# Reordering VectorE's and GpSimd's work within a step of a fused RWKV and SwiGLU block

**Profiler page.** One profiled execution on the slowest core, in us unless ns is written; L12 is line 12 of the kernel. 1 busy time (PEld: TensorE's weight loads), 2 busy tenths in 40 slices (PEclk: granted clock), 3 DMA queues, 4 the chain that ended last, 5 costly groups with the idle time before them and its releaser, 6 DMA issues. The chain is left out here.

```text
span 2635.1 us, 55314 instructions
## 1 busy us (share of the span) xinstructions
PE 2312.5 (88%) x16192; PEld 1527.0 (58%) x16192; DVE 2152.1 (82%) x3368; ACT 1562.8 (59%) x3048; POOL 1252.3 (48%) x1936
## 2 busy tenths in 40 slices
PE   5325999999999999999999999998999999999997
PEld 1313666666566656665666656665666666666654
DVE  7955788888888888888888888888888888888875
ACT  3555656665566656665666666655666666656532
POOL 7623544455445544454455444554455445544431
PEclk9657999999999999999999999999999999999999
DMA  5401000100001000100001000100001000100000
GB/s 156 149 16 37 21 25 17 37 29 27 17 21 41 29 18 25 37 30 26 17 21 41 29 19 21 41 29 19 21 25 42 21 26 22 41 29 17 9 13 12
DMA packets 46476, 84.26 MB, mean 32 GB/s; under 512 B 10928, under 2 KB 10928, under 8 KB 45112
## 3 DMA queue, kind: packets, MB, share of 16 engines
q1 hardware_dynamic: 39200, 80.05, 9.1%
q10 hardware_dynamic: 6944, 0.29, 0.2%
HBM read 63.47 MB, written 16.86 MB: 30 GB/s over the span
## 5 line engine op out<-in xcount | busy, mean ns | idle before, releaser
L1144 PE MATMUL bank<-w_gu,xT 128*128 128x352 f16 x6144 | 949.9, 313 | 12.3 <-issue 11.1
L1144 PEld LDWEIGHTS bank<-w_gu,xT 128*128 128x128 f16 x6144 | 601.9, 98 | 343.5 <-issue 15.7
L1144 PE MATMUL bank<-mixed,w_pr 128*128 128x256 f16 x4608 | 516.9, 274 | 0.0
L1257 PE MATMUL bank<-w_dn,h2T 128*128 128x512 f16 x2112 | 505.2, 395 | 5.8 <-ACT h2T L894 5.8
L1144 PEld LDWEIGHTS bank<-mixed,w_pr 128*128 128x128 f16 x4608 | 452.7, 98 | 58.8
L1257 PEld LDWEIGHTS bank<-w_dn,h2T 128*128 128x128 f16 x2112 | 208.7, 102 | 246.5 <-issue 39.5
L385 POOL TENSOR_SCALAR st<-st 128x1 f32<-128x1 f32 x128 | 80.1, 626 | 474.1 <-DVE st L381 473.9
L284 ACT ACTIVATE mixed<-bank,a_now 128x128 f32<-128x128 f32 x768 | 293.5, 491 | 0.0
L284 ACT ACTIVATE before<-bank,a_before 128x128 f32<-128x128 f32 x768 | 281.8, 468 | 13.3 <-PE bank L261 9.0
L1092 DVE SCALAR_TENSOR_TENSOR h<-bank,sg 128x352 f32<-128x352 f32 x256 | 133.7, 522 | 181.5 <-ACT sg L884 181.0
L862 POOL COPY carry<-num 128x2 f32<-128x2 f32 x64 | 19.1, 298 | 541.0 <-DVE den L1115 541.0
(11 more groups left out here) (120 smaller groups left out, 3573.0 us busy)
## 6 DMA issues: line engine op xcount, KB each, us to landing
xa<-in_L_attn_x_dram SPq DMA_DIRECT2D x64, 256.0 KB, 2.7
x<-in_L_attn_x_dram SPq DMA_DIRECT2D x64, 256.0 KB, 2.8
out_dram<-x SPq DMA_DIRECT2D x64, 256.0 KB, 2.0
tab<-mod_dram SPq DMA_DIRECT2D x8, 1024.0 KB, 4.6
x<-in_L_wmod_dram SPq DMA_DIRECT2D x3, 1024.0 KB, 5.4
mixed<-in_L_wmod_dram SPq DMA_DIRECT2D x3, 1024.0 KB, 6.7
mixed<-in_L_ffn_w_down_dram SPq DMA_DIRECT2D x4, 704.0 KB, 5.8
tab<-mod_dram SPq DMA_DIRECT2D x8, 256.0 KB, 3.1
```

Source lines behind the costliest of these rows:

```text
L1144: last = nc.tensor.matmul(out, left[k][a], right[k][b], start=(k == 0 and i == 0), stop=(k == n - 1 and i == 2))
L1257: last = nc.tensor.matmul(ps_o[:, :], h2T[:, 2 * k + a, :], w_dn[:, b, k, :], start=(k == 0 and i == 0), stop=(k == IC - 1 and i == 2))
```

**Timings so far.**

| | before |
|---|---|
| time, median of 3 runs | 2633.9 us (2633.27 to 2635.56) |
| the profiled execution's own time | 2636.91 us |
| its span | 2635.1 us |
| TensorE (PE) busy | 2312.5 us, 88% |
| VectorE (DVE) busy | 2152.1 us, 82% |
| ScalarE (ACT) busy | 1562.8 us, 59% |
| GpSimd (POOL) busy | 1252.3 us, 48% |
| mean granted TensorE clock | 0.955 |

**Computes.**

```python
h = _layernorm(x) * (1 + ca) + sa
x = x + ga * attn(h)      # k, v, r projections; num/den scan; sigmoid(r) * num/den; Wo; + bo
h = _layernorm(x) * (1 + cb) + sb
x = x + gb * ffn(h)

def ffn(x, w_gate, w_up, w_down):
    gate = fp4_linear(x, w_gate)         # 512 -> 1408
    y = fp4_linear(x, w_up)
    h = silu(gate) * y
    return fp4_linear(h, w_down)         # fp4_linear quantises its input x, too

def step(carry, kv):                     # of the attention
    num, den = carry
    k_t, v_t = kv
    e = exp(time_first + k_t)
    out_t = (num + e * v_t) / (den + e)
    ek = exp(k_t)
    return ((td * num + ek * v_t, td * den + ek), out_t)
```

**Change tried.** Within a step, VectorE's order becomes: the scaled feed-forward output of the tile before (now into a buffer `fin` of its own instead of `tq`), the first gated piece, the first norm's statistics and the mixing sum, the second gated piece, and the first half's quantisation with the attention output in between as before. The residual sum with `fin` moves from the start of the step to just before the fourth gated piece. Steps 1 to 4 of the second half (`q1`) then run without `qx` between them; `qx` 1 and 2 follow, then `q1` 5 to 8, then `qx` 3 and 4, the scan's product, `qx` 5 to 8, and all four scans with the quotient. GpSimd takes the low part of the attention rows before the first norm's factors, and its third low mixing input before the second norm's factors. Its bias sum moves to the end of the step before, behind a wait for VectorE's value in front of the reciprocal. The load of the table rows moves one step earlier to match. ScalarE's and TensorE's programs are not touched.

```diff
--- before.py
+++ after.py
@@ -87,6 +87,7 @@
         xT = sb("xT", [P, 2, KC, P], F16)
 
         tq = sb("tq", [P, HALF], F32)
+        fin = sb("fin", [P, H], F32)
         sq = sb("sq", [P, HALF], BF16)
         sqx = sb("sqx", [P, H], BF16)
         nq = sb("nq", [P, HALF], F16)
@@ -759,14 +760,6 @@
                         if past(later(m, -4)):
                             sp.wait_ge(stored[m[1] % 4], came(sp, later(m, -4), 4))
                         sp.dma_start(x2[:, m[1] % 4, :], tile_of(xt, m)).then_inc(xr_in[m[1] % 4], 16)
-                    if runs(later(g, 1)) and (j + 1) % SEQ == 0:
-
-
-                        if past(g):
-                            sp.wait_ge(o_v, nth(sp, o_v, g, 1))
-                            sp.wait_ge(aff_p, nth(sp, aff_p, g))
-                        sp.dma_start(tab[:, 0:4, :], mod_of(t + (j + 1) // SEQ)[:, 0:4, :].to_broadcast([P, 4, H])
-                                     ).then_inc(tab_in, 16)
                     if runs(g) and j % SEQ == 0:
 
                         if past(o):
@@ -775,6 +768,14 @@
                     if runs(o):
                         sp.wait_ge(fin_v, nth(sp, fin_v, o))
                         sp.dma_start(tile_of(ot, o), x2[:, o[1] % 4, :]).then_inc(stored[o[1] % 4], 16)
+                    n = later(g, 1)
+                    if runs(later(g, 2)) and (j + 2) % SEQ == 0:
+
+                        if past(n):
+                            sp.wait_ge(o_v, nth(sp, o_v, n, 1))
+                            sp.wait_ge(aff_p, nth(sp, aff_p, n))
+                        sp.dma_start(tab[:, 0:4, :], mod_of(t + (j + 2) // SEQ)[:, 0:4, :].to_broadcast([P, 4, H])
+                                     ).then_inc(tab_in, 16)
                 each_step(sp, step)
                 for s in stored:
                     sp.wait_ge(s, 16 * TILES // len(stored))
@@ -805,13 +806,6 @@
                                 nc.gpsimd.memset(s[:, :, 0:1], 0.0).then_inc(cin_p, 1)
                             else:
                                 nc.gpsimd.tensor_copy(s[:, :, 0:1], carry[:, n, oc:oc + 2].unsqueeze(2)).then_inc(cin_p, 1)
-                    n = later(g, 5)
-                    if runs(n):
-                        ln1_factors(pool, n)
-                    n = later(g, 4)
-                    if runs(n):
-
-                        pool.wait_ge(mix_v, nth(pool, mix_v, n))
                     p = later(g, 2)
                     if runs(p):
 
@@ -820,27 +814,24 @@
                         pool.wait_ge(rwh_s, nth(pool, rwh_s, p))
                         nc.gpsimd.tensor_tensor(rw[:, cp, 1, oc:oc + 2, :], th[:, :, :], rw[:, cp, 0, oc:oc + 2, :],
                                                 ALU.subtract).then_inc(rwl_p, 1)
-                    n = later(g, 1)
-                    if runs(n):
-
-                        pool.wait_ge(xr_in[n[1] % 4], came(pool, n, 4))
-                        pool.wait_ge(tab_in, reg(pool, (t + (n[1] // SEQ + 1)) * 16))
-                        nc.gpsimd.tensor_tensor(x2[:, n[1] % 4, :], x2[:, n[1] % 4, :], tab[:, 0, :], ALU.add).then_inc(bias_p, 1)
-                    n = later(g, 4)
-                    if runs(n):
-                        low_inputs(n, (0, 1))
+                    if runs(later(g, 5)):
+                        ln1_factors(pool, later(g, 5))
+                    if runs(later(g, 4)):
+                        low_inputs(later(g, 4), (0, 1))
                     if runs(g):
                         pool.wait_ge(hq_v, nth(pool, hq_v, g, 1))
                         scale_parts(pool, NBH, 0, SQ, hq_p, lambda k: count(hq_p, g, k))
                     n = later(g, 1)
+                    if runs(n):
+
+                        pool.wait_ge(o_v, nth(pool, o_v, n, 2))
+                    if runs(later(g, 4)):
+                        low_inputs(later(g, 4), (2,))
                     if runs(n):
                         pool.wait_ge(o_v, nth(pool, o_v, n))
                         if past(later(n, -1)):
                             pool.wait_ge(o_s, nth(pool, o_s, later(n, -1)))
                         norm_factors(pool, st2, o_p, lambda k: count(o_p, n, k))
-                    if runs(later(g, 4)):
-                        low_inputs(later(g, 4), (2,))
-                    if runs(n):
 
                         pool.wait_ge(o_s, nth(pool, o_s, n))
                         pool.wait_ge(tab_in, reg(pool, (t + (n[1] // SEQ + 1)) * 16))
@@ -860,6 +851,14 @@
                         pool.wait_ge(wkv_v, nth(pool, wkv_v, p, 5))
                         for n, s in enumerate((num, den)):
                             nc.gpsimd.tensor_copy(carry[:, n, oc:oc + 2].unsqueeze(2), s[:, :, CH:CH + 1]).then_inc(cout_p, 1)
+                    n = later(g, 2)
+                    if runs(n):
+
+                        if runs(p):
+                            pool.wait_ge(wkv_v, nth(pool, wkv_v, p, 9))
+                        pool.wait_ge(xr_in[n[1] % 4], came(pool, n, 4))
+                        pool.wait_ge(tab_in, reg(pool, (t + (n[1] // SEQ + 1)) * 16))
+                        nc.gpsimd.tensor_tensor(x2[:, n[1] % 4, :], x2[:, n[1] % 4, :], tab[:, 0, :], ALU.add).then_inc(bias_p, 1)
                 each_step(pool, step)
 
 
@@ -980,24 +979,7 @@
             def _(dve):
                 def step(g):
                     t, j = g
-                    o = later(g, -1)
-                    if runs(o):
-
-                        dve.wait_ge(dn_t, nth(dve, dn_t, o))
-                        dve.wait_ge(gb_in, (t + (o[1] // SEQ + 1)) * 16)
-                        nc.vector.scalar_tensor_tensor(tq[:, 0:H], ps_o[:, :], 1.0 / (SQ * SW), tab[:, 4, :],
-                                                       ALU.mult, ALU.mult).then_inc(fin_v, 1)
-                    n1, n4, n = later(g, 5), later(g, 4), later(g, 1)
-                    p = later(g, 3)
-                    if runs(n1):
-                        ln1_stats(dve, n1)
-                    if runs(o):
-                        dve.wait_ge(fin_v, nth(dve, fin_v, o, 1))
-                        nc.vector.tensor_tensor(x2[:, o[1] % 4, :], tq[:, 0:H], x2[:, o[1] % 4, :], ALU.add).then_inc(fin_v, 1)
-                    if runs(n4):
-                        mix(n4)
-                    if runs(g):
-                        gated(g, 0)
+                    o, n, n1, n4, p = (later(g, k) for k in (-1, 1, 5, 4, 3))
 
                     def q0(k):
                         quantise(dve, k, h2[:, 0, :], h2[:, 0, :], sq, NBH, 0, h2l[:, 0, 0, :], h2l[:, 1, 0, :],
@@ -1011,6 +993,18 @@
                         quantise(dve, k, hx[:, :], hx[:, :], sqx, NB, 2, hxl[:, 0, :], hxl[:, 1, :],
                                  xq_v, lambda k: count(xq_v, n, k), pairs=True, ready=lambda: dve.wait_ge(xq_p, nth(dve, xq_p, n)))
 
+                    if runs(o):
+
+                        dve.wait_ge(dn_t, nth(dve, dn_t, o))
+                        dve.wait_ge(gb_in, (t + (o[1] // SEQ + 1)) * 16)
+                        nc.vector.scalar_tensor_tensor(fin[:, :], ps_o[:, :], 1.0 / (SQ * SW), tab[:, 4, :],
+                                                       ALU.mult, ALU.mult).then_inc(fin_v, 1)
+                    if runs(g):
+                        gated(g, 0)
+                    if runs(n1):
+                        ln1_stats(dve, n1)
+                    if runs(n4):
+                        mix(n4)
                     if runs(g):
                         gated(g, 1)
                         dve.wait_ge(h2_v, nth(dve, h2_v, g, 2))
@@ -1044,44 +1038,39 @@
                             dve.wait_ge(ht_t, nth(dve, ht_t, later(g, -1)))
                         q0(7)
                         q0(8)
+                    if runs(o):
+                        dve.wait_ge(fin_v, nth(dve, fin_v, o, 1))
+                        nc.vector.tensor_tensor(x2[:, o[1] % 4, :], fin[:, :], x2[:, o[1] % 4, :], ALU.add).then_inc(fin_v, 1)
+                    if runs(g):
                         gated(g, 3)
                         dve.wait_ge(h2_v, nth(dve, h2_v, g, 4))
-
-                    for k in range(1, 5):
-                        if runs(g):
+                        for k in range(1, 5):
                             q1(k)
-                        if runs(n) and runs(p):
-                            if k == 1:
-                                dve.wait_ge(aff_p, nth(dve, aff_p, n))
-                            qx(k)
+                    if runs(n):
+                        dve.wait_ge(aff_p, nth(dve, aff_p, n))
+                        qx(1)
+                        qx(2)
                     if runs(g):
                         dve.wait_ge(hq_s, nth(dve, hq_s, g, 2))
                         for k in range(5, 9):
                             q1(k)
-                    if runs(n) and not runs(p):
-                        dve.wait_ge(aff_p, nth(dve, aff_p, n))
-                        for k in range(1, 5):
-                            qx(k)
+                    if runs(n):
+                        qx(3)
```

(13 more changed lines are left out.)

**Forecast.** The prediction took ScalarE's wait for the row's scaling, ahead of the copy the down products need, as limiting: 2.2 us a step, net 2.0 with smaller terms, over 61 full steps 122 us on 2633.9, giving 2756 us, range 2680 to 2800.

**Effect.** Run time went up by 8.5%.

The changed kernel takes 2858.69 us (median of 4, 2858.17 to 2859.25) against 2633.59 us beside it: a ratio of 1.0853, 95% interval 1.0835 to 1.0872. That is 225 us more, outside the predicted range of 2680 to 2800 us.

A forecast was written before the change was run, and what follows sets the result against it.

The forecast's parts named there:

- an earlier product from VectorE buys at most 0.24 us: Square of the second half on ScalarE: it had waited only 0.24 us for VectorE, so an earlier product gains no more.
- the down products start 2.2 us later in each step: ScalarE's first copy into h2T, behind the row's square: down products start near 1414.85 or 1415.1 us instead of 1412.67.
- The step that failed: Down products after the new pause: only their later start was counted, 2.2 us a step, with no term for the clock.
- The smaller terms: Mixing sum delays ScalarE's second SiLU, some 0.5 us on the path; GpSimd's earlier low part saves about that or slightly more.
- GpSimd's earlier low part: Low part of the attention rows comes sooner, saving TensorE about as much as the mixing sum's 0.5 us or a little more.
- The mixing sum was to cost 0.5 us a step: Mixing sum of 1.75 us, now after the first gated product, holds back ScalarE's second SiLU: some 0.5 us on the path.
- The way to a gain that I had named: ScalarE's work ahead of the half's square moves forward; half of 1.85 us goes each step, about 2577 us. Chance faster: 0.11.

**Why the prediction was wrong.**

The kernel became slower, as forecast, but by 225 us instead of 122. The main cause: VectorE now scales the row behind the gated values' second half, while ScalarE's program has the row's square ahead of the first copy that the down products need. ScalarE waits, and TensorE stands still in front of the down products: 131.1 us in all, against 5.8. By the end of that pause the granted clock has fallen, to 0.50 in the step shown, and the same down products take 636.1 us instead of 505.2. With the row's scaling put back alone the changed kernel took 2705.0 us instead of 2858.7; with this part alone in the kernel before it took 2803.2. The second cause is the mixing sum behind the first gated product: two of ScalarE's casts of that sum stand ahead of its second SiLU, which started 1.13 us after its products in place of 0.40 us. With that put back as well the time was 2582.0 us.

TensorE's lines in four traces, in us, close the account:

| | before | changed | row put back | row and mixing sum put back |
|---|---|---|---|---|
| down products, busy | 505.2 | 636.1 | 541.0 | 492.5 |
| wait before them | 5.8 | 131.1 | 5.6 | 5.5 |
| half's transposes, busy | 116.8 | 112.7 | 132.9 | 113.9 |
| wait before them | 148.7 | 152.0 | 209.8 | 155.7 |
| wait for GpSimd before the attention output | 42.4 | 10.8 | 10.8 | 10.8 |
| sum | 818.9 | 1042.7 | 900.1 | 778.4 |
| span | 2635.1 | 2857.4 | 2704.9 | 2582.1 |

From before to changed the sum grows by 223.8 us and the span by 222.3; from the third column to the fourth they fall by 121.7 and 122.8.

- The step that said an earlier product from VectorE buys at most 0.24 us, as ScalarE is busy ahead of the half's square: it held. In the step shown the half's product was done at 1513.67 us and its square started at 1514.15, as ScalarE was busy until then, and the wait before the half's transposes stayed at 1.8 us a step.
- The step that had the down products start 2.2 us later in each step, because ScalarE comes to the copy only after the row's square: it held. They start 2.24 us later in the step shown, and the new wait is 125 us over the trace (131.1 less 5.8), where 61 times 2.2 is 134. (The copy's end had been put at 1415.1 us, where its terms, 1412.8 and 2.18, give 1415.0: 0.1 us a step, some 6 us in all.) The Trainium skill, "TensorE: Matmul & The Clock Gate", section "Architectural detail: the array is 16× 32×32, not 1× 128×128", says that "ACT/DVE are strict FIFO". The traces agree: the copy's source was ready with the first transposes (they end at 1516.2) and the copy ran at 1519.97, right behind the square and the tanh.
- The step that failed: I priced the pause as a delay only and let TensorE run at full speed after it. The one step I had read shows 5.34 us for 24 down products behind a pause of 2.00 us, and I carried that number over to two pauses, 1.79 and 2.08 us, with 0.95 us of transposes between. The granted clock fell to 0.50 behind them, and the products' line grew by 130.9 us. That step was a lucky one: of the 21 steps of the kernel before with a pause of 1.98 to 2.01 us, 9 had slow products. With the row's scaling moved later in the kernel before and nothing else, the first pause was 1.42 us in most steps and the second 2.08 us, and in all 61 steps the products were slow, 6.64 to 8.28 us. With nine matmuls of no use in the second pause, and the down products starting no earlier than without them, these took 486.0 us and the kernel 2744.8: 114 us less, though it did more work. Had this term been in the sum, about 130 us on top of 122, it would have been 2886 us, 27 us over.
- The same page of the Trainium skill, section "What's actually happening", says of the slow matmuls at a kernel's start that "the ramp penalty is <1% of a typical kernel span". The loss here is not that one: the low clock came back in each step, and the growth of the down products' line is 130.9 of 2857.4 us, 4.6%.
- The smaller terms. GpSimd's earlier low part was to save about half a microsecond a step; the wait fell by 31.6 us, 0.52 a step. But with only the row's scaling moved and GpSimd as it was, this wait fell just as far, to 12.1 us; in the changed kernel its fall is no proof of GpSimd's order. That the order matters was seen when the mixing sum alone was moved in the kernel before: the wait rose to 88.5 us. The mixing sum was to cost 0.5 us a step, some 31 us. Put back behind the row's fix, it was worth 123 us, 2.0 a step: in the table above 54.1 us of waiting, 19.0 us of slower transposes and 48.5 us of slower down products. The slower ones are the same instructions at a lower mean granted clock (0.936 against 0.962), so over half of it again came through the clock. What had been priced, at 0.5 us, was the waiting, and that was 0.9 us a step.
- The two causes don't simply add. 154 us for the row and 123 for the mixing sum are their worth when undone in that order; undoing the mixing sum first was not tried. In the kernel before the same two parts alone cost 168 and 152 us, together more than the whole change lost.

The way to a gain that I had named, ScalarE moving forward and shortening the pause, did not show: the wait before the half's transposes is 155.7 us (148.7 before) even in the fastest kernel, the changed one with both moves put back. It is 51 us faster than the kernel before (its span 53.0 us shorter), and the table's sum gives 40.5 of these: 31.6 us less waiting for GpSimd, 12.7 us less for the down products, of which 8 of 61 steps were slow in place of 16, and 2.9 us less for the transposes, against 7.0 us more waiting for the half. The attention output's matmuls give 4.8 us more (178.1 against 182.9), and the rest is in small items. Which of the four remaining parts brings them was not taken apart.

**What to carry to other kernels.**

When one engine's order is changed, read the fixed programs of the others for what stands behind the delayed value, even if it needs nothing of it: here the row's square, which the down products don't need, held back the copy that they do. Price a new pause of TensorE twice, as the pause and as the work after it at the lower clock, and look whether the kernel before already pays for it in some steps: 16 of its 61 full steps had slow down products, all of them behind a pause of 1.98 us or more, which was the warning. One step read from a trace does not show it; the spread over all steps does. A reordering that loses can hold a gain: with two of its moves taken back, this one was 2.0% faster than the kernel before.

**What the runs showed of the hardware.**

A pause of 1.43 us, 0.96 us of transposes and no second pause left the clock at 1.00, while 1.79 us, 0.95 us of transposes and 2.08 us more took it to 0.50 for the first 5 us of the products that followed. In the kernel before, with one pause, none of the 31 steps with at most 1.49 us had slow products, and 9 of the 21 steps with 1.98 to 2.01 us had. With the row's scaling alone moved later, a pause of 1.42 us, the same transposes and a second pause of 2.08 us gave slow products every time. Nine matmuls that compute nothing of use, put into the second pause, made the kernel 114 us faster, since they kept the clock up: I had not expected that more work on the bounding engine could pay so well.
